# Conditioned attention on one core: order of reads, output projections and block transposes, and a new order at the end

## The diff under test

- Queue: the reads of the probabilities of step s are issued directly behind their put, in slot s, and no longer at the start of slot s + 1. In the slots with s % 4 == 1, the put and the reads of z2 (and of z) stand together ahead of the put of the probabilities.
- VectorE: for those slots the normalisation of y and the block transposes of y and z move from the end of the slot before (the one with the moments) to behind the four maxima.
- Start: z of the first four sequences is normalised before the vector table is copied, into another bank, and TensorE's transposes of z no longer wait for that copy.
- End: the output projections of sequences 24 to 31 are held back until the loop has ended, one slot earlier than before; their order, banks and buffers are new, the last probabilities go to z's buffer, all four of their transposes are kept by VectorE, and three modulations move from ScalarE to VectorE or from the DMA route to TensorE's transposes.

```diff
 @@ constants
-        h_banks = [score[0], score[1], score[2], score[3]]
-        o_banks = [bank_a, bank_t, bank_y, bank_b]
+        HELD = SEQS - 2 * GB
+        o_banks = dict(zip(range(HELD, SEQS), (bank_a, bank_b, bank_y, bank_a, bank_b, bank_y, bank_t, bank_a)))
 @@ SyncE
-            for s in range(SEQS + 3):
-                if within(s - 1) and s - 1 < LAST:
-                    move_probs(s - 1)
-                if 0 <= s - 5 < SEQS - GB:
+            for s in range(LAST - 1):
+                if 0 <= s - 5 and s % KT != 1:
                     move_z2(s - 5)
-                if ZD <= s + 6 < SEQS:
+                if ZD <= s + 6 < SEQS and s % KT != 1:
                     move_z(s + 6)
...
+                if s % KT == 1 and s > GB:
+                    put_z2(s - 5)
+                    if ZD <= s + 6 < SEQS:
+                        put_z(s + 6)
+                    move_z2(s - 5)
+                    if ZD <= s + 6 < SEQS:
+                        move_z(s + 6)
+                put_probs(s)
+                move_probs(s)
                 if s - 6 >= 0:
                     store(s - 6)
-                if 0 <= s - 4 < SEQS - GB:
+                if 0 <= s - 4 and s % KT:
                     put_z2(s - 4)
-                if ZD <= s + 7 < SEQS:
+                if ZD <= s + 7 < SEQS and s % KT:
                     put_z(s + 7)
 @@ TensorE
-            nc.tensor.transpose(bank_t[:, 0:64], vec_rows[:, :], ident[0:64, 0:64]).then_inc(vec_turned, 1)
-            pe.wait_ge(vec_kept, 1)
+            nc.tensor.transpose(score[1][:, 0:64], vec_rows[:, :], ident[0:64, 0:64]).then_inc(vec_turned, 1)
...
+            scores(LAST)
+            pe.wait_ge(pair_kept, LAST - 1)
+            turn_probs(LAST - 1, 3)
+            turn_z2(HELD + 3, bank_b)
+            project_out(HELD, o_banks[HELD])
+            turn_last_probs(0)
+            pe.wait_ge(u_done, HELD + 4)
+            project_out(HELD + 1, o_banks[HELD + 1], 0, 6)
+            pe.wait_ge(y_done, LAST - 1)
+            weigh(LAST - 1)
+            turn_last_probs(1)
+            turn_last_probs(2)
+            turn_last_probs(3)
+            turn_y(LAST - 1)
+            project_out(HELD + 1, o_banks[HELD + 1], 6, 3)
+            weigh(LAST)
+            project_out(HELD + 1, o_banks[HELD + 1], 9, 3)
+            pe.wait_ge(y_done, LAST)
+            project_out(HELD + 2, o_banks[HELD + 2], 0, 4)
+            turn_y(LAST)
+            project_out(HELD + 2, o_banks[HELD + 2], 4, 8)
+            pe.wait_ge(out_added, HELD + 1)
+            project_out(HELD + 3, o_banks[HELD + 3], 0, 6)
+            turn_z2(SEQS - GB, score[0])
+            project_out(HELD + 3, o_banks[HELD + 3], 6, 6)
+            for i in range(1, GB):
+                turn_z2(SEQS - GB + i, score[i])
...
 @@ VectorE
             stats_z(0, GB)
+            for m in range(GB):
+                normalise_z(m)
             ve.wait_ge(vec_turned, 1)
...
+                if s % KT == 1 and s > GB:
+                    normalise_y(s - 5)
+                    block_z2(s - 5)
+                    if ZD <= s + 6 < SEQS:
+                        block_z(s + 6)
                 if s + 5 < ZD:
                     split_z(s + 5, bank_y)
...
-                if within(s - 4):
+                if 0 <= s - 4 and s < LAST - 1 and s % KT:
                     normalise_y(s - 4)
-                if 0 <= s - 4 < SEQS - GB:
                     block_z2(s - 4)
...
                 if ZD <= s + 7 < SEQS:
                     normalise_z(s + 7)
-                    block_z(s + 7)
+                    if s % KT:
+                        block_z(s + 7)
+            silu(HELD + 1)
+            modulate_moved(HELD + 2)
+            for h in range(HPT):
+                maxima(LAST, h)
+            silu(HELD + 2)
+            modulate(HELD + 3, bank_b)
+            for h in range(HPT):
+                keep_last_probs(h)
+            silu(HELD + 3)
+            divide_y(LAST - 1)
+            stats_y(LAST - 1)
+            add_out(HELD, o_banks[HELD])
+            divide_y(LAST)
+            stats_y(LAST)
+            moments_y(G - 1)
...
```

More of the change, by code:

```diff
@@ L118, in cond_attention @@
         probsT = {h: sb(f"probsT{h}", [P, GT])[:, :] for h in range(MOVED, HPT)}
+        last_probs = [z[:, h, :] for h in range(HPT)]
         last_probsT = [v[0][:, h, :] for h in range(HPT)]
@@ L151, in cond_attention, with hpart @@
         z_banks = [bank_t, bank_y, score[2], score[3]]
-        h_banks = [score[0], score[1], score[2], score[3]]
-        o_banks = [bank_a, bank_t, bank_y, bank_b]
+        HELD = SEQS - 2 * GB
+        o_banks = dict(zip(range(HELD, SEQS), (bank_a, bank_b, bank_y, bank_a, bank_b, bank_y, bank_t, bank_a)))
         def part(n):
             return n % 2 if n < SEQS - GB else (n - 2) % 4
+        def hpart(n):
+            return n % 2 if n < HELD else n % 4
         ident_done, consts_done = sem("ident_done"), sem("consts_done")
@@ L196, in within, with y_bank @@
             return 0 <= m < SEQS
+        def y_bank(s):
+            return bank_t if s == LAST else bank_y
         @block.sync
@@ L308, in _ @@
                     load_mask_parts(s // KT + 1)
-                if GB <= s - 3 < SEQS:
+                if GB <= s - 3:
                     load_res(s - 3)
-                if s < LAST:
-                    put_probs(s)
+                if s % KT == 1 and s > GB:
[7 more added lines that the diff above has]
+                move_probs(s)
                 if s - 6 >= 0:
                     store(s - 6)
-                if 0 <= s - 4 < SEQS - GB:
+                if 0 <= s - 4 and s % KT:
                     put_z2(s - 4)
-                if ZD <= s + 7 < SEQS:
+                if ZD <= s + 7 < SEQS and s % KT:
                     put_z(s + 7)
-            for n in range(SEQS - GB + 1, SEQS):
+            move_z2(LAST - 6)
+            load_res(LAST - 4)
+            put_z2(LAST - 5)
+            move_z2(LAST - 5)
+            put_probs(LAST - 1)
+            move_probs(LAST - 1)
+            for n in range(HELD, SEQS - GB):
+                store(n)
+                load_res(n + GB)
+            for n in range(SEQS - GB, SEQS):
                 store(n)
@@ L360, in project_out @@
                     pe.wait_ge(h_split, n + 1)
-                hi, lo = hT_hi[part(n)], hT_lo[part(n)]
+                hi, lo = hT_hi[hpart(n)], hT_lo[hpart(n)]
                 last = products(bank[:, :], three(lambda k: hi[:, k, :], lambda k: lo[:, k, :],
@@ L410, in turn_probs, with turn_last_probs @@
                 last.then_inc(pair_turned, 1)
-            def turn_last_probs(h, bank):
+            def turn_last_probs(h):
                 pe.wait_ge(exp_done, HPT * LAST + h + 1)
@@ L415, in turn_last_probs @@
                     cols = slice(b * P, (b + 1) * P)
-                    last = nc.tensor.transpose(bank[:, cols], probs[h][:, cols], ident[:, :])
+                    last = nc.tensor.transpose(score[h][:, cols], last_probs[h][:, cols], ident[:, :])
                 last.then_inc(probs_turned, 1)
@@ L428, in weigh @@
                 turned = p_turns[:, :].rearrange("p (a h b n) -> p h b a n", a=GB, h=MOVED, b=GB)
+                into = y_bank(s)
                 for b in range(GB):
@@ L433, in weigh @@
                         moving = turned[:, h, b, :, :] if whole is None else whole[:, cols].rearrange("p (a n) -> p a n", a=GB)
-                        last = mm(bank_y[HD * h:HD * (h + 1), cols].rearrange("p (a n) -> p a n", a=GB),
+                        last = mm(into[HD * h:HD * (h + 1), cols].rearrange("p (a n) -> p a n", a=GB),
                                   v[g % 2][:, b, t * P + HD * h:t * P + HD * (h + 1)], moving, start=True, stop=True, tile_position=(0, HD * h))
@@ L440, in turn_y @@
                 for b in range(GB):
-                    last = nc.tensor.transpose(bank_y[:, b * P:(b + 1) * P], yT[:, b * P:(b + 1) * P], ident[:, :])
+                    last = nc.tensor.transpose(y_bank(s)[:, b * P:(b + 1) * P], yT[:, b * P:(b + 1) * P], ident[:, :])
                 last.then_inc(y_turned, 1)
@@ L504, in embed_sum @@
                 last.then_inc(emb_summed, 1)
-            for s in range(SEQS + 1):
-                if within(s):
-                    scores(s)
+            for s in range(LAST):
+                scores(s)
                 if s == 0:
@@ L515, in _ @@
                     turn_z(GB, bank_t)
-                if 0 < s <= LAST:
+                if 0 < s:
                     if s == 1:
@@ L542, in _ @@
                     project("k", s + 1)
[L543 to L550, removed]
                 if within(s - 1):
@@ L556, in _ @@
                     weigh(s - 1)
[L557 to L563, removed]
+                if 0 <= s - 6 < HELD:
+                    pe.wait_ge(q_kept, s + 2)
                     project_out(s - 6, bank_a, 0, 6)
@@ L571, in _ @@
                     turn_y(s - 1)
-                if within(s - 6) and s != LAST:
+                if 0 <= s - 6 < HELD:
```

(142 more changed lines are left out.)

## The program it belongs to

```python
# x (32,128,512) f32, cond (32,1024), mask (32,128); 16 heads of 32
xn = layer_norm(x, norm_w, norm_b)
q, k, v = (xn @ q_w + q_b), (xn @ k_w + k_b), (xn @ v_w + v_b) * mask
att = einsum('bnhl,bmhl->bnmh', q, k) + (1 - mask) * -1e6     # per head, no scale
att = softmax(att, axis=2)
y = einsum('bnmh,bmhl->bnhl', att, v).reshape(B, T, D)
scale, shift = split(silu(cond) @ emb_w + emb_b, 2)
h = layer_norm(y, sb_norm_w, sb_norm_b) * (1 + scale) + shift
return x + (silu(h) @ out_w + out_b)
```

## Where the time went without the edit

| what | before |
|---|---|
| time, median of 3 (lowest to highest) | 559.12 us (557.76 to 559.30) |
| profiled execution: own time, span of its profile | 560.12 us, 558.3 us |
| busy: TensorE, VectorE, ScalarE, GpSimd | 510.3, 400.4, 364.1, 155.3 us |
| TensorE busy and granted clock, 250 to 300 us | 50.0 of 50 us, 1.00 |
| the same, 500 to 520 us | 15.15 of 20 us, 0.83 |
| the same, 520 to 530 us | 4.98 of 10 us, 0.76 |
| the same, 530 to 540 us | 6.67 of 10 us, 0.67 |
| the same, 540 to 550 us | 9.78 of 10 us, 0.88 |

### Profiler output for the unedited kernel

One profiled execution on the slowest core, in us unless ns is written; L12 is line 12 of the kernel. 1 busy time (PEld: TensorE's weight loads), 2 busy tenths in 40 slices (PEclk: granted clock), 3 DMA queues, 4 the chain that ended last, 5 costly groups with the idle time before them and its releaser, 6 DMA issues.

```text
span 558.3 us, 11808 instructions
## 1 busy us (share of the span) xinstructions
PE 510.3 (91%) x4143; PEld 391.8 (70%) x4143; DVE 400.4 (72%) x888; ACT 364.1 (65%) x1382; POOL 155.3 (28%) x149
## 2 busy tenths in 40 slices
PE   1998999989999999999999999999999999897577
PEld 1676776767777677777777777767776777666455
DVE  5755768688877777777778878777777666665393
ACT  1715576557776777778776777677777777676430
POOL 3121111032323222333324332222242222211145
PEclk9899999999999999999999999999999999997869
DMA  8743476446676777677776777577767566565213
GB/s 244 261 152 108 151 256 206 132 127 197 211 236 205 235 227 233 207 229 245 246 242 172 233 238 235 198 234 232 208 206 211 190 188 189 154 207 150 76 39 113
DMA packets 75922, 109.19 MB, mean 196 GB/s; under 512 B 8456, under 2 KB 48968, under 8 KB 75864
## 3 DMA queue, kind: packets, MB, share of 16 engines
q1 hardware_dynamic: 75592, 108.34, 62.2%
q0 software_dynamic: 160, 0.07, 0.1%
q10 hardware_dynamic: 112, 0.03, 0.0%
HBM read 63.01 MB, written 45.40 MB: 194 GB/s over the span
## 4 chain that ended last, share of the span: by engine, by line
PE 62%; ACT 18%; DVE 12%; POOL 3%; issue 3%; DMA 1%; ACTq 0%; DVEq 0%; POOLq 0%
PE bank_a L332 22%; PE bank_b L332 22%; ACT score L627 9%; PE score L391 4%; PE bank_y L434 4%; ACT probs L627 3%; PE bank_y L441 3%; PE bank_t L409 2%; DVE stats L900 2%; DVE y L892 2%; POOL rstd L744 1%; DVE y L913 1%; ACT q_T L598 1%; DVE late L930 1%; DMA yT<-in_mask_BxS_ff_dram 1%
## 5 line engine op out<-in xcount | busy, mean ns | idle before, releaser
L627 ACT ACTIVATE score<-score,neg_max 128x128 f32<-128x128 f32 x372 | 130.0, 369 | 0.4
L749 POOL TENSOR_TENSOR v<-v,mask_tab 128x512 f32<-128x512 f32 x32 | 33.4, 1045 | 230.9 <-DVE v L867 230.9
L656 ACT ACTIVATE hT_hi<-late 128x512 fp32r<-128x512 f32 x30 | 19.0, 632 | 108.0 <-DVE late L930 108.0
L627 ACT ACTIVATION_READ_ACCUMULATOR score<-score,neg_max 128x1 f32 x372 | 87.9, 236 | 0.0
L873 DVE TENSOR_REDUCE neg_max<-score 128x4 f32<-128x512 f32 x128 | 79.2, 677 | 3.9 <-PE score L400 3.9
L880 DVE STREAM_TRANSPOSE p_blocks<-score 128x512 f32<-128x512 f32 x93 | 65.8, 710 | 20.9 <-ACT score L627 20.6
L890 DVE RECIPROCAL rsum<-exp_sum 128x16 f32<-128x16 f32 x32 | 8.1, 252 | 78.0 <-PE bank_y L441 78.0
L744 POOL TENSOR_TENSOR rstd<-var,minus_half 128x1 f32<-128x1 f32 (+1 forms) x37 | 25.0, 680 | 114.4 <-DVE var L908 64.9
L332 PE MATMUL bank_a<-wo_hi,hT_hi 128*128 128x512 f32 x108 | 49.5, 459 | 7.4 <-POOL hT_lo L780 7.4
L332 PE MATMUL bank_a<-zT_hi,wq_hi 128*128 128x512 f32 x128 | 54.1, 423 | 0.2 <-DVE res L935 0.2
L776 POOL TENSOR_TENSOR res<-res,o_bias 128x512 f32<-128x512 f32 x32 | 52.1, 1630 | 0.4 <-DMA res<-in_x_dram 0.4
(11 more groups left out here) (182 smaller groups left out, 1213.5 us busy)
## 6 DMA issues: line engine op xcount, KB each, us to landing
p_dram<-p_blocks SPq DMA_DIRECT2D x31, 768.0 KB, 4.1
p_turns<-p_dram SPq DMA_DIRECT2D x124, 192.0 KB, 3.4
late<-z_dram SPq DMA_DIRECT2D x152, 64.0 KB, 3.1
z<-in_x_dram SPq DMA_DIRECT2D x32, 256.0 KB, 2.8
res<-in_x_dram SPq DMA_DIRECT2D x32, 256.0 KB, 3.0
out_dram<-res SPq DMA_DIRECT2D x32, 256.0 KB, 2.0
z_dram<-late SPq DMA_DIRECT2D x28, 256.0 KB, 2.0
z_dram<-z_blocks SPq DMA_DIRECT2D x20, 256.0 KB, 2.0
```

What stands on the lines that cost most here:

```text
L627: last = act_fn(into[:, cols], score[h][:, cols], ACT.Exp, bias=neg_max[:, s % 2, c:c + 1], accum_out=exp_sum[:, s % 2, c:c + 1])
L656: act_fn(hT_hi[part(n)][:, :, :], act[part(n)].rearrange("p (k n) -> p k n", k=KT), ACT.Copy).then_inc(hhi_done, 1)
L749: nc.gpsimd.tensor_tensor(mine, mine, mask_tab[:, m:m + 1].broadcast_to([P, D]), ALU.mult).then_inc(v_masked, 1)
```

## On the chip

The kernel now needs 5.3% more time.

| | before | changed |
|---|---|---|
| time, median | 559.08 us (557.76 to 559.30) | 588.92 us (584.56 to 592.14) |
| ratio, 95% interval | | 1.053 (1.045 to 1.061) |
| profiled execution: own time, span | 560.12, 558.3 us | 591.08, 589.2 us |
| start of the division of y, step 7 | 171.17 us | 168.25 us |
| the same, step 29 | 503.11 us | 541.46 us |

The kernel became slower. The division of y (`y<-bank_y,rsum` on VectorE) comes once a slot, so its starts serve as marks. The stretch up to step 7 gained 2.9 us, the tail gained 7.5 us, and the 22 slots between lost 373.2 - 331.9 = 41.3 us. The question is why a slot takes 1.9 us longer.

The account below looks back on a forecast made before the run. The prediction took TensorE to bound the main loop. From 559.1 us it subtracted 8 for the loop, 1 for the head and 13 for the tail, giving 537 us, with a range of 530 to 549 us.

Parts of the forecast that it names:

- The reads directly behind the put: Main loop: probabilities' reads issued directly behind their put, part of about 8 of 15.1 us expected back from TensorE's waits.
- The order behind the moments: Slots behind the moments: VectorE's normalisation and block transposes go behind the next maxima, part of about 8 us back.
- The strongest way to slower: In seven slots VectorE work ahead of the probabilities' transposes delays scores, 14 us; with tail at low clock, about 566 us.
- Head and tail: Head: z no longer waits for the column copy, about 1 us; tail: held projections fill attention waits, 13 us.
- the 2 us more: Tail: the last scores start about 2 us earlier because the projection in front of them moves back.

## Looking back

### Why the prediction was wrong

The main cause of the loss: with the reads of the probabilities issued directly behind their put, the one queue that issues every transfer has to stand until that put has landed, then again until the put of z2 has landed, and this chain (16.3 us in a slot followed from put to put) is longer than the 14.8 us between two puts before. That part made alone on the kernel before took 591.94 us against 558.27; with it alone undone the changed kernel took 543.68 us. The queue's waits for its own two puts were 12.4 us before and 200.9 us after.

- **The reads directly behind the put: the step that failed.** The prediction counted on about 8 us back in the loop, out of 15.1 us that TensorE waited for these reads (6.6 us) and for yT (8.5 us), and took the earlier issue of the reads as part of the gain. It put the wait for the put at nothing: it costed the move from TensorE's side only and never followed the queue. The reads can't be issued before the put has landed (4.1 us before, 4.6 after), and everything in program order behind them waits too: the store, both z puts, their reads, the loads, and the next put of the probabilities. From step 8 to step 25 the put of the probabilities itself came 5.3 to 8.6 us after VectorE had finished its data, where it had come at most 1.4 us after. The weighing's waits rose from 7.5 to 35.7 us.
- **What the profile of before had to say.** Its issue order with the reads moved, and its own durations (4.1 landing + 1.9 reads + 0.5 store + 2.0 landing + 3.7 reads + 1.0 loads, sum 13.2 us), would still have fitted into 14.8 us, with 1.6 us to spare. That thin margin was the warning. In the slot followed, the landing of z2's put took 1.9 us more than that, the first landing 0.7 and the loads 0.6 us more, and the chain passed the slot. Yet the slower landing alone costs no pace: with reads of other data that did not need the put, z2's put landed after 4.7 us and a slot took 14.92 us, as with the reads back in the next slot. A wait for the first put with z2's put still landing after 2.0 us was not run.
- **The order behind the moments.** It was right that VectorE's order there delays later steps: with the reads back in the next slot, the new order brought 6.0 us (549.65 to 543.68), of the 8 forecast. But only the weighing's wait was shortened, from 8.2 to 4.2 us; the wait for yT, counted as well, went only from 9.0 to 8.2 us. With the reads behind the put no gain from it shows (593.47 us without the order, 593.70 us with it, each with executions 6 to 8 us apart).
- **The strongest way to slower** was placed on that order, VectorE's three operations ahead of the transposes at 14 us. The runs show no such cost: the order gained 6.0 us. The loss came through the queue, which the prediction did not name. Its price of 566 us was too small as well, and does not follow from its terms: 559.1 + 14 - 1 for the head, with no gain in loop and tail, is 572 us.
- **Head and tail.** Forecast 1 + 13 us; with the reads back in the next slot and the old order behind the moments, so that only head and tail were new, they gave 8.6 us (549.65 against 558.27). In the profiles of these two the division of y in step 0 comes 1.2 us earlier, which is the head. From the last scores to the end it takes 45.2 instead of 54.2 us, where 43 was forecast, so the held projections do shorten the tail about as foreseen. But the last scores came only 1.2 us earlier (502.91 instead of 504.11 us), which is the head again: the 2 us more that the prediction expected there did not come. That makes 10.2 us between the profiles; the medians differ by less, as the profiled execution of the kernel before was a long one (560.12 us). In the changed kernel the stretch from the division of step 29 to the end became 7.5 us shorter.
- **Sum.** Without the failed step the changed kernel takes 543.68 us, inside the range given of 530 to 549 us, with 14.6 of the 22 us forecast; with it, 588.92 us. The chance of 0.04 for slower was far too small for a change that puts a new wait into a queue that everything shares.

The Trainium skill, "DMA: Bandwidth & Descriptors", section "Anatomy of one DMA — SWDGE (gpsimd) path", says that DMA engines do not wait on semaphores, and that a semaphore wait is taken on the issuing sequencer before dispatch. The trace agrees, for SyncE's queue: 119.4 us of waits for the put stand in the queue, and the reads behind the put at 222.40 us are issued only at 227.18 us, when it has landed.

### What to carry to other kernels

A queue that issues in program order is an engine: add up its issues and the landings it must wait for in one period, and compare the sum with the period, before moving a dependent read closer to its put. Leave a margin: here the sum from the old durations (13.2 us) passed and the kernel still lost, because the landings grew when the transfers moved closer together. Leave independent issues between a put and its reads; the last place where a read may stand is set by its consumer, and here the weighing came a whole slot later. When reads are moved, look also at what they stood between: the same reads had covered the landing of the next put. Whether a second issuing queue would remove the loss was not run.

### What the runs showed of the hardware that was not expected

- A put of 256 KB to DRAM landed after 2.0 us (median) in the kernel before and with the reads in the next slot, and after 4.2 to 4.8 us where the store and both z puts are issued directly behind 768 KB of reads. The store of the output went from 2.0 to 4.2 us. In that stretch the three writes also stand 0.5 us apart instead of 1.2 us; which of the two slows them was not isolated.
- Issuing four reads takes 1.73 to 1.83 us of the queue as a rule, with single groups of 2.9 us (the reads of z2 from 253.19 us in the changed kernel).
- The granted clock fell with the waits: over 150 to 450 us it was 1.00 before and 0.96 in the changed kernel, where TensorE had pauses of up to 3.2 us ahead of the weighing. What the lower clock adds to the loss was not isolated.
